# GpSimd waits for the landing of its indirect transfers after every eighth of them

**Profile.** One profiled execution on the slowest core, in us unless ns is written; L12 is line 12 of the kernel. 1 busy time (PEld: TensorE's weight loads), 2 busy tenths in 40 slices (PEclk: granted clock), 3 DMA queues, 4 the chain that ended last, 5 costly groups with the idle time before them and its releaser, 6 DMA issues.

```text
span 2988.5 us, 37782 instructions
## 1 busy us (share of the span) xinstructions
PE 1940.0 (65%) x10220; PEld 1716.4 (57%) x10220; DVE 1631.8 (55%) x5158; ACT 891.1 (30%) x2543; POOL 2150.8 (72%) x2168
## 2 busy tenths in 40 slices
PE   2687778884333333322997157777777578988885
PEld 1365555663333333312996057777777378888885
DVE  9988877774222222247775044554544754444446
ACT  0054445553000000001112034444433444444441
POOL 4877777777777777778777777777775277777771
PEclk9999999998555555555556567777776776666665
DMA  2000000001322222230000034444444244444432
GB/s 85 1 3 5 5 5 5 5 5 26 111 80 77 77 80 77 77 37 1 2 2 23 24 116 132 128 129 133 127 127 103 92 128 128 129 131 128 128 119 31
DMA packets 127567, 210.78 MB, mean 71 GB/s; under 512 B 59466, under 2 KB 70412, under 8 KB 126988
## 3 DMA queue, kind: packets, MB, share of 16 engines
q0 software_dynamic: 82944, 146.87, 18.1%
q1 hardware_dynamic: 44428, 61.51, 6.7%
HBM read 193.75 MB, written 14.47 MB: 70 GB/s over the span
## 4 chain that ended last, share of the span: by engine, by line
POOL 55%; issue 20%; DVE 13%; DMA 7%; PE 4%; ACT 1%; POOLq 0%; DVEq 0%; ACTq 0%
POOL arena L1161 13%; POOL kv L804 12%; POOL grouped_d L601 11%; POOL sorted_d L592 10%; POOL kv L1161 9%; DMA arena<-kv_d,S 4%; DMA kv<-kv_d,S 3%; DVE arena L386 3%; PE PS L536 1%; DVE work L1181 1%; DVE work L1198 1%; DVE red L1186 1%; DVE arena L384 1%; PE PS L510 1%; DVE arena L651 1%
## 5 line engine op out<-in xcount | busy, mean ns | idle before, releaser
L1161 POOL DMA_INDIRECT arena<-kv_d,S x528 | 514.9, 975 | 160.8 <-issue 152.0
L601 POOL DMA_INDIRECT grouped_d<-pay,rows x416 | 446.1, 1072 | 170.0 <-issue 131.8
L1263 PE MATMUL PS<-work,R 128*128 128x128 f32 x1760 | 529.1, 398 | 25.0 <-DVE work L1198 24.2
L804 POOL DMA_INDIRECT kv<-kv_d,S x440 | 425.6, 967 | 134.1 <-issue 132.3
L1253 PE MATMUL PS<-arena,work 128*128 x1760 | 377.0, 381 | 212.4 <-DVE work L1181 197.9
L592 POOL DMA_INDIRECT sorted_d<-S,rows x416 | 413.7, 994 | 134.8 <-issue 134.2
L1161 POOL DMA_INDIRECT kv<-kv_d,S x352 | 343.6, 976 | 174.6 <-issue 101.4
L1253 PEld LDWEIGHTS PS<-arena,work 128*128 128x128 f32 x1760 | 326.5, 277 | 223.7 <-issue 223.0
L885 PE MATMUL PS<-R,work 128*128 x880 | 215.5, 427 | 340.2 <-DVE work L846 340.2
L885 PEld LDWEIGHTS PS<-R,work 128*128 128x128 f32 x880 | 195.7, 327 | 360.2 <-issue 360.2
L1263 PEld LDWEIGHTS PS<-work,R 128*128 128x128 f32 x1760 | 380.5, 267 | 38.4 <-issue 37.7
(11 more groups left out here) (253 smaller groups left out, 3038.6 us busy)
## 6 DMA issues: line engine op xcount, KB each, us to landing
work<-segT_d SPq DMA_DIRECT2D x165, 256.0 KB, 3.4
kv<-kv_d,S POOLq DMA_INDIRECT x792, 2.5
arena<-kv_d,S POOLq DMA_INDIRECT x528, 2.9
grouped_d<-pay,rows POOLq DMA_INDIRECT x416
sorted_d<-S,rows POOLq DMA_INDIRECT x416
kv_d<-arena SPq DMA_DIRECT2D x12, 512.0 KB, 2.9
sorted_d<-S SPq DMA_DIRECT2D x1, 2200.0 KB, 9.4
S<-sorted_d SPq DMA_DIRECT2D x1, 2200.0 KB, 8.4
```

The lines of the kernel that those rows point to most:

```text
L601: gp.indirect_dma_start(out=grouped_d, out_offset=bass.IndirectOffsetOnAxis(ap=rows1[0:n, t:t + 1], axis=0), in_=pay1[0:n, t, :], in_offse ...
L804: gp.indirect_dma_start(out=kv[:, g % SLOTS, j, 0:2 * D0], out_offset=None, in_=kv0_d, in_offset=bass.IndirectOffsetOnAxis(ap=S0[:, t, 1:2 ...
L1161: gp.indirect_dma_start(out=ring[s][:, j, :], out_offset=None, in_=kv1_d[l], in_offset=bass.IndirectOffsetOnAxis(ap=S1[:, t, 1:2], axis=0) ...
L1263: nc.tensor.matmul(PS[:, ds(blocks[g % 3][j] * DM, DM)], R[:, s, j, :], vw[:, n % 3, j, :], start=False, stop=True, skip_group_check=True)
```

**Starting point.**

- median of 3 runs: 2991.03 us (2988.89 to 2991.33)
- profiled execution, its own time: 2990.33 us
- its span: 2988.5 us
- GpSimd (POOL) busy: 2150.8 us, 72%
- TensorE (PE) busy: 1940.0 us, 65%
- VectorE (DVE) busy: 1631.8 us, 55%
- ScalarE (ACT) busy: 891.1 us, 30%
- indirect transfers: 792 + 528 gathers, 416 + 416 scatters
- share of the 16 DMA engines, GpSimd's queue: 18.1%
- mean granted TensorE clock: 0.707 of full

**Task.**

```python
# x [3125, 64], src/dst [53125] (sorted by dst), edge_attr_8 [53125, 8]
h = relu(layernorm(x))
# layer "L0": 8 heads of 8
q, k, v = (h @ W + b for W, b in ((Wq, bq), (Wk, bk), (Wv, bv)))
logits = sum(q[dst] * k[src], -1) * scale + edge_attr_8
attn = segment_softmax(logits, dst)
x = x + segment_sum(v[src] * attn, dst) @ Wo + bo
h = relu(layernorm(x))
# layer "L1": twice, 4 heads of 32; here the rows are src and the columns dst
e = h @ W_P_w + W_P_b + W_pos
for l in range(2):
    q, k, v = e[src] @ qT[l], e[dst] @ kT[l], e[dst] @ vT[l]
    w = exp(clip(sum(q * k, -1), -10, 10))
    att = w / (segment_sum(w, src)[src] + 1e-8)
    e = layernorm(segment_sum(att * v, src) + e) * ln_scale + ln_bias
return x + e @ inv_w + inv_b
```

**Patch.** After the eighth, sixteenth and so on indirect transfer GpSimd waits until the semaphore of that transfer says that all of them so far have landed. This is done for the first scatter, for the second one from column 104 on, and for the gathers of all layers, there after every second group of four and on the semaphore of that group's buffer. The 104 columns that are scattered first stay as they are.

```diff
--- before.py
+++ after.py
@@ -30,6 +30,7 @@
 NG = T // TG
 BC = 8
 FAR = -1000
+BURST, OPEN = 8, 0
 CLAMPED = "the vector engine clamps the block numbers to the last block"
 EARLY, BESIDE, BETWEEN = 104, 0, 8
 PC = EC // 4
@@ -592,6 +593,8 @@
                 gp.indirect_dma_start(
                     out=sorted_d, out_offset=bass.IndirectOffsetOnAxis(ap=rows0[0:n, c:c + 1], axis=0),
                     in_=S0[0:n, c, :], in_offset=None).then_inc(s_sc0, 16)
+                if (c + 1) % BURST == 0:
+                    gp.wait_ge(s_sc0, 16 * (c + 1 - OPEN))
 
         def scatter1_gpsimd(gp, columns):
             for t in columns:
@@ -601,6 +604,8 @@
                 gp.indirect_dma_start(
                     out=grouped_d, out_offset=bass.IndirectOffsetOnAxis(ap=rows1[0:n, t:t + 1], axis=0),
                     in_=pay1[0:n, t, :], in_offset=None).then_inc(s_sc1, 16)
+                if t >= EARLY and (t + 1) % BURST == 0:
+                    gp.wait_ge(s_sc1, 16 * (t + 1 - OPEN))
 
         def scatters_gpsimd(gp):
             gp.wait_ge(s_fill, 32)
@@ -805,6 +810,8 @@
                         out=kv[:, g % SLOTS, j, 0:2 * D0], out_offset=None, in_=kv0_d,
                         in_offset=bass.IndirectOffsetOnAxis(ap=S0[:, t, 1:2].bitcast(i32), axis=0)
                     ).then_inc(s_kv0[g % SLOTS], 16)
+                if (g + 1) * TG % BURST == 0:
+                    gp.wait_ge(s_kv0[g % SLOTS], 16 * (TG * (g // SLOTS + 1) - OPEN))
 
         def seg0_vector(dve):
             dve.wait_ge(s_S, 16)
@@ -1161,6 +1168,8 @@
                     gp.indirect_dma_start(
                         out=ring[s][:, j, :], out_offset=None, in_=kv1_d[l],
                         in_offset=bass.IndirectOffsetOnAxis(ap=S1[:, t, 1:2], axis=0)).then_inc(s_kv1[s], 16)
+                if (g + 1) * TG % BURST == 0:
+                    gp.wait_ge(s_kv1[s], 16 * (TG * (n // RING + 1) - OPEN))
 
         def c_vector(dve, l):
             def one_hot_t(g):
```

**Effect.** New time over old: 1.1306, so slower.

| | before | after |
|---|---|---|
| median of 8 runs | 2989.75 us (2988.48 to 2991.33) | 3381.24 us (3373.38 to 3385.99) |
| ratio | | 1.1306, 95% interval 1.1294 to 1.1319 |
| span of the profiled execution | 2988.5 us | 3377.6 us |
| POOL busy | 2150.8 us | 2144.5 us |

A forecast was written before the change was run, and what follows sets the result against it. GpSimd was taken to bound the kernel wherever the change acts; 82 us (scatters), 82 us (first gather) and 209 us (layers) sum to 373 us on 2991, predicting 3365 us, range 3270 to 3470.

The forecast's parts named there:

- GpSimd is the path in each stage: Wherever the change acts: GpSimd holds about 75% of the chain with its gaps, so waits sum and hardly anything is given back.
- The price of a wait: At each of 256 GpSimd waits: landing from the start of issue, plus 0.26 us, minus the old period of 1.27 us.
- first gather: First gather: 55 added waits at 1.5 us each, 82 us.
- two layers' gathers: Gathers of the two layers: 110 added waits, landing at 2.9 us, 1.9 us each, 209 us.
- the scatters' landing: Rank loop and second scatter: last scatter landed 1.89 us after its start, so 0.9 us each, 91 waits, 82 us.
- The aside that a wait at the end of a stage costs a little less: Last wait of each stage: said to cost a little less than the others; no size given.
- What might have made it larger: Layers' gathers: some gathers landed 3.9 us after issue; if the waits meet those, another 110 us on top.
- What might have made it smaller: GpSimd's transfers: landings get quicker on a drained queue; no size given.
- The way to the other side: Remaining 2048 issues: draining shortens each by more than 0.2 us, ending near 2950 us; chance of faster 0.03.

**Why the prediction was right.**

It said 3365 us (3270 to 3470) with a chance of 0.96 for slower; measured were 3381.24 us against 2989.75 us, a ratio of 1.1306 (1.1294 to 1.1319).

**The main cause** is that after every eighth indirect transfer GpSimd, which sets the pace of the kernel from the first scatter to the last gather, now stands until that transfer has landed, and used to issue the next one instead. The four stages in which it does so (two of scatters, the first gather, the two layers) grew by 383.9 of the 389.1 us by which the span grew. When the gathers' waits were kept but pointed at the group of four before, which had landed by then, the kernel took 3104.93 us; with these waits taken out it took 3108.01 us. So it is the exposed landing that costs, and a wait that is met when it is reached costs nothing that can be seen.

**That GpSimd is the path in each stage**, read from its 75% share of the chain with its gaps, was right. With the waits left only behind the scatters, the kernel lost 114.6 us, as the two scatter stages had shown in the trace (67.0 + 44.4 us); nothing was given back later. In the kernel after, no wait of GpSimd for a buffer to come free stands in the profile.

**The price of a wait**, landing from the start of issue, plus 0.26 us to wake, minus the old period of 1.27 us, was right: the gathers' waits were forecast at 1.5 us (first gather) and 1.9 us (layers), and their mean wait of 1.81 and 2.16 us, less the ordinary gap of 0.30 us, is 1.51 and 1.86 us. With the last of eight left outstanding, one wait in a layer fell from 2.03 to 0.83 us, one issue's time, and the loss of the two gather stages from 272.5 to 58.9 us.

**The terms**, forecast against measured by stage:

| | waits | forecast us | stage grew by us |
|---|---|---|---|
| scatters | 91 | 82 | 111.4 |
| first gather | 55 | 82 | 78.0 |
| two layers' gathers | 110 | 209 | 194.5 |
| borders between stages and the end | | 0 | 5.3 |

The term that was mis-sized is the scatters' landing, and with it their price of 0.9 us a wait. The prediction took 1.89 us from the last scatter of the kernel before. That one carries the last column, 53,125 - 415 x 128 = 5 edges, and not 128. In the kernel after, GpSimd stands 1.33 us behind the five-row column of the first scatter and 1.42 us, the median, behind those of 128 rows, whose issue takes 0.96 us in place of 0.88. So a full scatter lands 0.96 + 1.42 - 0.26 = 2.12 us after its start. The page of the kernel with a wait after every fourth transfer, which has a median for these landings, says the same:

```profile
grouped_d<-pay,rows POOLq DMA_INDIRECT x416, 2.1
```

The price is then 1.11 us, 101 us for 91 waits; most of the other 10 us are nine waits of 1.8 to 3.0 us, 8.4 us in sum above the median. The layers were forecast with the median of one of their two kinds of buffer, 2.9 us, and the price came out; what made them 14.5 us cheaper is that only 108 of the 110 waits delay anything (the last of each layer does not) and that the issues took 5.0 us less, 853.5 us in place of 858.5, while idle time grew by 199.5 us.

The total came nearer than its terms. The forecast was 29.4 us short in the scatters and 5.3 us at the borders, and 18.5 us long in the gathers: that these partly cancel is luck. **The aside that a wait at the end of a stage costs a little less** was right for the layers and wrong for the first gather, where GpSimd stood 5.62 us behind the last transfer, 5.3 us more than the gap there before. It stood 4.26 us with a wait after every fourth transfer; why the last gather lands so late stays open.

**What might have made it larger**, that the layers' waits would meet landings of 3.9 us for another 110 us, did not come. Such a landing is a wait of about 3.2 us (3.9 + 0.26 - 0.95 of issue), and 5 of the 108 waits in the layers were as long. **What might have made it smaller**, quicker landings on a drained queue, did not come either: the medians were 2.7 and 2.8 us, before 2.5 and 2.9 us.

**The way to the other side**, that issues are slowed by outstanding transfers, would have had to save some 190 us in the layers to pay for the waits there; 5 us came. Over both layers the 880 issues took 858.5 us before, 853.5 us after, 841.2 us with the last transfer left open and 831.9 us with a wait after every fourth. That order does not follow how far the queue is drained, since leaving one open gives shorter issues than leaving none. What the traces show beside every long issue is an instruction of VectorE (see the last section).

The Trainium skill (DMA: Bandwidth & Descriptors, "Anatomy of one DMA — SWDGE (gpsimd) path") says that the fixed cost of about 2 us of such a DMA is mostly the time until completion is confirmed, and not its setup. The traces agree in kind: 0.95 us of issue, in which GpSimd is busy, and 1.2 us (scatter) to 1.8 us (gathers in the layers) behind it, in which it is free unless it is made to wait. They do not show how much of that second part is movement of data and how much its confirmation.

**What to carry to other kernels.**

Where one engine issues small transfers back to back and sets the pace, a wait for its own last transfer costs the exposed part of one landing each time: landing from the start of issue, plus the wake, minus one period; here 1.2 to 1.9 us against a period of 1.27 us. If transfers in flight must be bounded, wait for an older one: with four younger ones issued behind it the wait was free, and with one it was already four fifths cheaper. Before a landing is taken from a trace as the price of hundreds, look at whether that transfer has the size of the others.

**What the runs showed of the hardware.**

- Landings did not get quicker when the stream was drained: the medians of the gathers are 2.5 and 2.9 us with no wait, 2.7 and 2.8 us with a wait after every eighth and the same after every fourth transfer. That is no test of deep queues: issues start 1.25 us apart and land 2.1 to 2.9 us after their start, so by an estimate from these about three transfers are in flight at most in any of these kernels.
- Some issues of GpSimd are longer than the usual 0.95 us, and each of them has the same instruction of VectorE beside it. Of the 880 in the layers, 112 took over 1.05 us before the change, 74 after, 32 with the last transfer left open and none with a wait after every fourth. All 218 of the long ones overlap VectorE's `TENSOR_SCALAR` of 128x512 f32 from bf16, which usually takes 0.48 us and began between 0.69 us before and 0.55 us after the issue did:

```profile
2040.09 1.22 POOL L1168 DMA_INDIRECT arena<-kv_d,S  x1 [0.30 <-issue]
2040.41 0.48 DVE L1182 TENSOR_SCALAR work<-work,node 128x512 f32<-128x512 bf16 x1
```

  With a wait after every fourth transfer nearly all of these instructions begin 0.6 us or more into an issue, and no issue is long. That fits a wait shortening issues only by moving them against VectorE's work. That VectorE's instruction is the cause was not tried by an experiment, and an overlap alone does not always lengthen an issue (141 of the short ones have it before the change).
- In the layers TensorE's granted clock was 0.70 before, 0.64 after and 0.55 with a wait after every fourth, means of stretches at its two levels (0.5 and 1.0 of full, 1.2 and 2.4 GHz), and its busy time for the same matmuls rose from 937.8 to 1033.9 and 1151.6 us. It had room: it was busy for 79, 75 and 72% of the stage, whose length went by GpSimd's waits throughout.
